# A fused RWKV block with a ternary feed-forward: attention weights cast from DRAM to DRAM, ternary weights prepared on ScalarE

## The chip, the cores and the metric

The kernel runs on all 8 cores of one Trainium2 chip. Each core takes one of the 8 sequences of the batch and a full copy of the weights; the cores don't talk to one another. The metric is device time in microseconds of the slowest core, and less is better.

## The reference, cut to what matters

For each sequence (8192 rows of 1024 numbers, fp32) the reference computes

```
xn  = layernorm(x)
out = x + attention_block(xn) + ternary_ffn(xn)

attention_block(x):                      # RWKV v4
  h = LN1(x), shifted by one row and mixed -> xk, xv, xr
  k, v, r = xk @ Wk, xv @ Wv, xr @ Wr
  x = x + (sigmoid(r) * wkv(k, v)) @ Wo  # wkv: an exponential-decay recurrence along the rows
  h = LN2(x), shifted and mixed -> xk, xr
  return x + sigmoid(xr @ cm_Wr) * (relu(xk @ cm_Wk)**2 @ cm_Wv)

ternary_ffn(x):
  return gelu(x @ T(W1).T + b1) @ T(W2).T + b2
  T(w) = clip(round(w / max(mean(|w|), 1e-8)), -1, 1)
```

The weights arrive in fp32. T(w) needs one pass over a matrix for the mean of the magnitudes, and a second one for the values -1, 0 and 1.

## The kernel before

The sequence is cut into 16 tiles of 512 rows (`NT`), held transposed: 128 partitions by 8 chunks of 512. Matmuls are bf16, in blocks of 8 (`block`), each block giving 128 x 512 fp32 in one of 8 PSUM banks. Weights lie in DRAM in rows of 128 partitions and stream through rings of SBUF slots: `ringA` (name `ra`) for the key, value and receptance weights `wkvr`, `ringC` (`rc`) for `cwr`, and `ringB` (`rb`) for all others (`wo`, `cwk`, `cwv`, `w1t`, `w2t`). `zdram` holds a bf16 copy of each matrix; a name with a z in front, such as `zcwk`, means that copy.

`fetch` loads a row of weights. The first time, GpSimd (POOL) issues a load that casts fp32 to bf16 into the slot, and SyncE (SP) writes the slot back to the copy; the slot is free when the matmuls and the write-back are done. From then on SP loads the bf16 copy.

A program in Python writes out the instruction order of each engine. `Lanes` weaves work on VectorE (DVE) and ScalarE (ACT), given as generators, between the matmul blocks: `advance` moves a position by a block's estimated time and lends the lanes a budget of DVE time; a lane with a low number goes first. `finish_lanes` empties all lanes at the end of a tile.

The ternary half runs four tiles behind the attention half (`LAG = 4`). The main loop, for tile t and f = t - 4:

```
if f >= 0: w1_stage(f)          # 32 blocks, gelu on ACT, from SBUF tile xk2
wo_stage(t), ln2_stats, ln2_apply
if f >= 0: w2_stage(f)          # 32 blocks, result added and stored
channel_stage(t)                # 32 cwk blocks, then 8 cwr and 32 cwv blocks,
                                # with kvr_group(t + 1) (3 blocks and the recurrence) woven in
finish_lanes()
```

So tiles 0 to 3 have no ternary matmuls. In them the ternary weights are prepared on DVE, in a lane of lowest rank (`EARLY`, number 5), in 64 blocks of 128 x 1024 fp32, 32 of each matrix. `tern_sum` (tiles 0 and 1) loads a block through POOL and sums magnitudes with a `tensor_reduce`. `tern_threshold` adds up over the partitions with a matmul and makes two thresholds. `tern_write` (tile 2 for `w1t`, tile 3 for `w2t`) loads each block again, makes one flag by a comparison (into `XC`), and the ternary value by a second operation from the block and the flag; POOL stores it to the copy. The fp32 blocks go through slots 5 and 6 of `ringB`, the results through slot 4; until tile 4 the ring itself has four slots (`NB_EARLY`), then seven.

Behind tile 15 the last three ternary tiles run alone: `load_xnf` loads the normalised rows of a tile to `xk2`, then come `w1_stage` and `w2_stage`.

Of the kernel before, what the change touches and what calls it, by code (L numbers as in the profile page):

```python
# [9 lines left out]
BF16 = mybir.dt.bfloat16  # L10
AF = mybir.ActivationFunctionType
# [48 lines left out]
class Lanes:  # L60


    def __init__(self):
        self.pos = 0.0
        self.budget = 0.0
        self.lanes = []

# [35 lines left out]

    def advance(self, ns, used=0.0):
        self.pos += ns
        self.budget += ns * 0.93 - used
        self.pump()


def build_program(t_total=T_TOTAL):  # L110
# [35 lines left out]
    for val, t in cst.items():  # L146
# [6 lines left out]
    thr = S("thr", [128, 4])  # L153
# [29 lines left out]
    tin = [ringB[NB_EARLY + 1].bitcast(F32), ringB[NB_EARLY + 2].bitcast(F32)]  # L183
    tout = ringB[NB_EARLY]
    tflag = [t.bitcast(BF16) for t in XC]
# [65 lines left out]

    def fetch(w, row):

        ring = RING.get(w, rB)
        i = ring.at % ring.n
        ring.at += 1
        slot = ring.slots[i]
        rows = slice(row * 128, (row + 1) * 128)
        sem = f"{ring.name}{i}"
        if (w, row) in zready:  # L260
            ready = dma("sync", sem, slot[:], zdram[w][rows, :], *ring.free[i], *zready[(w, row)])
            back = None
        else:
            ready = dma("gpsimd", f"G{sem}", slot[:], wdram[w][rows, :], *ring.free[i])
            back = dma("sync", f"W{sem}", zdram[w][rows, :], slot[:], ready)
            zready[(w, row)] = [back]
        return slot, ready, ring, i, back

    def release(unit, tok):
        ring, i, back = unit[2], unit[3], unit[4]  # L270
        ring.free[i] = [tok, back]
# [244 lines left out]
    tern = {"in": 0, "out": 0}  # L516
    ti_free = [None, None]
    to_free = [None, None]

    def tern_load(w, n, after):  # L520
        i = tern["in"] % 2
        tern["in"] += 1
        row, half = n // 2, n % 2
        tok = dma("gpsimd", f"TI{i}", tin[i][:], wdram[w][row * 128:(row + 1) * 128, half * 1024:(half + 1) * 1024],
                  ti_free[i], *after)
        return i, tok

    def tern_sum(w, base, lo, hi):
        nxt = tern_load(w, lo, ())
        for n in range(lo, hi):  # L530
            i, tok = nxt
            nxt = tern_load(w, n + 1, ()) if n + 1 < hi else None
            ti_free[i] = DVE(lambda v, i=i, n=n: v.tensor_reduce(  # L533
                out=acc[:, base + n:base + n + 1], in_=tin[i][:], axis=AX, op=ALU.add,
                apply_absolute_value=True), tok)
            tk["acc"] = ti_free[i]
            yield 1230.0
            yield -3500.0

    def tern_threshold(col, base):  # L540
        r = DVE(lambda v: v.tensor_reduce(out=tsum[:, col:col + 1], in_=acc[:, base:base + 32], axis=AX, op=ALU.add),
                tk["acc"])
# [3 lines left out]
        a = DVE(lambda v: v.tensor_scalar(out=thr[:, 2 * col:2 * col + 1], in0=pb[bk][:, 0:1],  # L546
                                          scalar1=1.0 / (E * FF), scalar2=1e-8, op0=ALU.mult, op1=ALU.max), m)
        bank_free[bk] = [a]
        b = DVE(lambda v: v.tensor_scalar_mul(out=thr[:, 2 * col + 1:2 * col + 2], in0=thr[:, 2 * col:2 * col + 1],
                                              scalar1=-0.5), a)  # L550
        tk[f"thr{col}"] = DVE(lambda v: v.tensor_scalar_mul(out=thr[:, 2 * col:2 * col + 1],
                                                            in0=thr[:, 2 * col:2 * col + 1], scalar1=0.5), b)
# [400 lines left out]
```

How the kernel before makes its waits and increments, by code:

```python
            def body(eng):  # L835
                for ws, fn, sem, by in st.ops[name]:
                    for s, v in ws:
                        eng.wait_ge(sems[s], v)
                    ins = fn(eng)
                    if sem is not None:
                        ins.then_inc(sems[sem], by)
```

## Time and profile before

| | us |
|---|---|
| median of 3 runs | 5688.98 |
| lowest run | 5688.87 |
| the profiled execution | 5679.41 |
| its span on core 0, the slowest | 5677.8 |
| spans of the 8 cores | 5663.2 to 5677.8 |
| busy in that span: TensorE (PE) | 4822.2 |
| VectorE (DVE) | 2894.2 |
| ScalarE (ACT) | 2032.5 |
| GpSimd (POOL) | 433.9 |

The profile follows core 0. Matmuls are pipelined, so a busy PE isn't yet PE at its peak. PE is the busiest engine over the whole span, but the early tiles differ from the later ones, so the table of stretches below is cut by stage. Engines run their own queues in order; a wait at the head of a queue holds all that stands behind it.

### The profile page before, as it was taken

Reading aid. Unit: us, or ns where it says so; the run is one execution under the profiler, and the core shown is the slowest. Engines: PE = TensorE matmul, PEld = TensorE weight load, DVE = VectorE, ACT = ScalarE, POOL = GpSimd, SP = SyncE. Lnnn points to the kernel's source line nnn. Section 1 sums busy time; section 2 is a strip of 40 time slices with the busy share of each in tenths; the row PEclk is TensorE's granted clock in tenths of the full one; section 3 lists DMA queues with packets and bytes.
Section 4 is the critical chain, followed back from the end, with each engine's and each line's share of the span. In section 5 each row is a group of like instructions: output and inputs, shape, how many; then the busy total and the mean of one; then the engine's idle time right before and its main releaser. Section 6 shows DMA issues by size and latency. Waiting matters only on the chain.

```text
span 5677.8 us, 63436 instructions; the slowest of 8 cores (5663.2 to 5677.8 us)
## 1 busy us (share of the span) xinstructions
PE 4822.2 (85%) x21486; PEld 2157.6 (38%) x21924; DVE 2894.2 (51%) x3300; ACT 2032.5 (36%) x3500; POOL 433.9 (8%) x808
## 2 busy tenths in 40 slices
PE   3556671845739999999999999999999999999998
PEld 1222230322314444444444444444444444444443
DVE  5634664756754646555555655555555564420111
ACT  2322420414313434343535344444344343433111
POOL 0000001011010000001010000000000000000111
PEclk9788895977969999999999999999999999999999
DMA  4565544555466564646464656555555555555665
GB/s 115 114 175 136 183 144 141 192 163 172 141 202 202 169 219 162 222 162 222 167 215 162 206 178 197 191 184 190 198 189 197 195 176 191 176 187 179 202 207 171
DMA packets 274636, 1021.41 MB, mean 180 GB/s; under 512 B 36240, under 2 KB 36240, under 8 KB 268176
## 3 DMA queue, kind: packets, MB, share of 16 engines
q1 hardware_dynamic: 195408, 704.80, 37.1%
q0 software_dynamic: 78912, 312.53, 18.8%
q8 instruction: 183, 3.00, 0.2%
q14 instruction: 133, 1.09, 0.1%
HBM read 916.52 MB, written 127.93 MB: 184 GB/s over the span
## 4 chain that ended last, share of the span: by engine, by line
PE 76%; DMA 10%; DVE 8%; issue 3%; ACT 2%; POOL 0%; SPq 0%; DVEq 0%; another core or an unknown queue 0%; ACTq 0%; POOLq 0%
PE pb L280 74%; DMA rb<-w2t 3%; DMA rb<-w1t 3%; DMA rb<-cwv 1%; DMA rb<-cwk 1%; DMA ra<-zwkvr 1%; DVE rb L565 1%; DVE acc L533 1%; PE pb L667 1%; DVE xr L365 1%; DVE W L463 1%; DVE TT L360 0%; DVE AB L471 0%; PE pb L328 0%; DVE AB L467 0%
## 5 line engine op out<-in xcount | busy, mean ns | idle before, releaser
L280 PE MATMUL pb<-xk,rb 128*128 128x512 bf16 x8031 | 1799.4, 382 | 296.3 <-DMA rb<-zw1t 110.3
L280 PE MATMUL pb<-big,rb 128*128 128x512 bf16 x8026 | 1791.2, 379 | 12.8 <-DMA rb<-cwv 4.2
L280 PEld LDWEIGHTS pb<-xk,rb 128*128 128x128 bf16 x8192 | 801.7, 98 | 1284.6 <-issue 345.3
L280 PEld LDWEIGHTS pb<-big,rb 128*128 128x128 bf16 x8192 | 801.6, 98 | 975.8 <-issue 12.9
L596 ACT ACTIVATE big<-pb,c_b1f 128x512 bf16<-128x512 f32 x512 | 349.2, 686 | 630.4 <-PE pb L280 613.1
L686 ACT ACTIVATE RC<-pb 128x512 f32<-128x512 f32 x512 | 299.6, 585 | 650.0 <-PE pb L280 638.6
L628 DVE SCALAR_TENSOR_TENSOR RO<-pb,c_b2f,RO 128x512 f32<-128x512 f32 x128 | 95.9, 750 | 620.9 <-PE pb L280 526.4
L280 PE MATMUL pb<-xk,ra 128*128 128x512 bf16 x1007 | 266.1, 409 | 142.2 <-DVE E L451 69.7
L688 ACT ACTIVATE big<-RC 128x512 bf16<-128x512 f32 x512 | 322.4, 630 | 48.4 <-ACT RC L686 1.8
L280 PE MATMUL pb<-att,rb 128*128 128x512 bf16 x1005 | 232.2, 390 | 121.8 <-DVE xn L651 118.6
L447 DVE SCALAR_TENSOR_TENSOR E<-W,wdec 128x512 f32<-128x512 f32 x128 | 96.2, 751 | 435.2 <-ACT W L441 430.3
L651 DVE TENSOR_TENSOR xn<-xn,pb 128x512 bf16<-128x512 bf16 x128 | 87.1, 687 | 423.0 <-PE pb L280 418.6
L280 PE MATMUL pb<-xr,rc 128*128 128x512 bf16 x1003 | 249.8, 390 | 53.6 <-DMA rc<-cwr 52.2
L280 PE MATMUL pb<-xv,ra 128*128 128x512 bf16 x1004 | 250.4, 390 | 11.0 <-DVE E L456 8.9
L722 DVE TENSOR_TENSOR RO<-pb,RC 128x512 f32<-128x512 f32 x128 | 88.2, 689 | 336.1 <-PE pb L280 325.8
L280 PE MATMUL pb<-xr,ra 128*128 128x512 bf16 x997 | 239.6, 380 | 1.2 <-issue 0.2
L655 ACT ACTIVATE TT<-xn 128x1024 bf16<-128x1024 bf16 x64 | 67.6, 1057 | 437.1 <-DVE xn L651 436.6
L700 ACT ACTIVATE RC<-pb 128x512 f32<-128x512 f32 x128 | 76.2, 595 | 398.5 <-PE pb L280 349.7
L454 ACT ACTIVATE E<-E 128x1024 f32<-128x1024 f32 x128 | 135.2, 1056 | 219.1 <-DVE E L451 219.1
L280 PEld LDWEIGHTS pb<-xk,ra 128*128 128x128 bf16 x1024 | 103.1, 103 | 284.6 <-issue 182.7
L443 DVE TENSOR_TENSOR_SCAN W<-wdec,carry,pb 128x512 f32<-128x512 f32 x128 | 163.5, 1278 | 91.8 <-PE pb L280 84.3
L280 PEld LDWEIGHTS pb<-att,rb 128*128 128x128 bf16 x1024 | 102.4, 100 | 249.7 <-issue 135.5
(103 smaller groups left out, 4238.2 us busy)
## 6 DMA issues: line engine op xcount, KB each, us to landing
rb<-zw1t SPq DMA_DIRECT2D x256, 512.0 KB, 4.2
rb<-zw2t SPq DMA_DIRECT2D x256, 512.0 KB, 3.8
rb<-zcwk SPq DMA_DIRECT2D x240, 512.0 KB, 4.7
rb<-zcwv SPq DMA_DIRECT2D x240, 512.0 KB, 5.2
ra<-zwkvr SPq DMA_DIRECT2D x120, 768.0 KB, 6.3
x<-xS POOLq DMA_DIRECT2D x16, 2048.0 KB, 13.9
rb<-w1t POOLq DMA_DIRECT2D x64, 512.0 KB, 5.9
resS<-RO POOLq DMA_DIRECT2D x128, 256.0 KB, 3.5
```

The lines of the kernel that those rows point to most:

```text
L280: tok = PE(lambda t, k=k: t.matmul(pb[bank][:], slot[:, col + k * 128:col + (k + 1) * 128], rhs[k], start=start and k == 0, stop=stop and ...
L443: p = DVE(lambda v: v.tensor_tensor_scan(out=W3[:, 0, 1:NT + 1], data0=w_b, data1=pb[kb][:], initial=carry[:, g, 0:1], op0=ALU.add, op1=AL ...
L447: d0 = DVE(lambda v: v.scalar_tensor_tensor(out=E3[:, 2, :], in0=W3[:, 0, 0:NT], scalar=wdec[:, g:g + 1], in1=W3[:, 0, 1:NT + 1], op0=ALU. ...
L454: ex = ACT(lambda s: s.activation(out=E3[:, 1:3, :], in_=E3[:, 1:3, :], func=AF.Exp), d0, d1)
L596: gel[m] = ACT(lambda s, m=m, bk=bk: s.activation(out=ck(big, m), in_=pb[bk][:], func=AF.Gelu, bias=cv["b1f"][:, m:m + 1]), tok, *big_free ...
L628: e1 = DVE(lambda v, r=r, c=c, bk=bk: v.scalar_tensor_tensor(out=RO[r][:], in0=pb[bk][:], scalar=cv["b2f"][:, c:c + 1], in1=RO[r][:], op0= ...
L651: ev = DVE(lambda v, c=c, bk=bk: v.tensor_add(ck(cur, c), ck(cur, c), pb[bk][:]), tok, xn_st[t])
L655: s = ACT(lambda s_, p=p: s_.activation(out=sq[:].rearrange("q a n -> q (a n)")[:, p * 1024:(p + 1) * 1024], in_=cur[:, p * 1024:(p + 1) * ...
L686: a1 = ACT(lambda s, i=i, bk=bk: s.activation(out=RC[i][:], in_=pb[bk][:], func=AF.Relu), tok, rl_free[i])
L688: sqr[m] = ACT(lambda s, i=i, m=m: s.activation(out=ck(big, m), in_=RC[i][:], func=AF.Square), a1, *big_free[m // 8])
L700: a1 = ACT(lambda s, i=i, bk=bk: s.activation(out=RC[i][:], in_=pb[bk][:], func=AF.Exp, scale=-1.0), tok, rl_free[i])
L722: e1 = DVE(lambda v, r=r, i=i: v.tensor_mul(RO[r][:], pb[bk][:], RC[i][:]), tok, a3, ro_free[r])
```

## The change

It has four parts. (1) `fetch` no longer casts. `cast` and `casts` issue 26 DMAs on POOL that read the fp32 weights in DRAM and write the bf16 copies in DRAM: ten (`wkvr` and `wo`) right behind the load of the first x, sixteen (`cwk`, then `cwr` with `cwv`) behind the first `ln0_apply`. Every fetch is then an SP load from the copy that waits for the cast's semaphore. (2) The magnitude sum is an ACT pass (`Abs` with `accum_out`, its bf16 output thrown away into `XC`); all 64 blocks of it belong to tile 1. (3) The ternary value is an ACT pass that multiplies by 1/mean and writes int8 (which rounds), and one DVE pass that clips the int8 to -1 and 1 and writes bf16 to `XC`, from where POOL stores it; `w1t` in tile 2, `w2t` in tile 3. The fp32 blocks have three slots. These steps aren't in a lane: `pace` runs one each time that the position has moved by 2700 ns (sums) or 5000 ns (writes), `pace_out` runs the rest at the tile's end. (4) Behind tile 15 `load_xnf(f + 1)` stands between `w1_stage(f)` and `w2_stage(f)`.

```diff
+    def pace(self, gen, every):
+        self.paced = [gen, every, self.pos]
+
+    def pace_out(self):
+        if self.paced is not None:
+            for _ in self.paced[0]:
+                pass
+            self.paced = None
+
     def advance(self, ns, used=0.0):
         self.pos += ns
+        while self.paced is not None and self.paced[2] <= self.pos:
+            self.paced[2] += self.paced[1]
+            if next(self.paced[0], None) is None:
+                self.paced = None
         self.budget += ns * 0.93 - used
         self.pump()
...
+    def cast(n, parts):
+        for w, lo, hi in parts:
+            rows = slice(lo * 128, hi * 128)
+            tok = dma("gpsimd", f"Z{n}", zdram[w][rows, :], wdram[w][rows, :])
+        for w, lo, hi in parts:
+            for row in range(lo, hi):
+                zready[(w, row)] = [tok]
+
+    CASTS = ([[("wkvr", i, i + 1)] for i in range(8)] + [[("wo", 2 * i, 2 * i + 2)] for i in range(2)]
+             + [[("cwk", 2 * i, 2 * i + 2)] for i in range(8)]
+             + [[("cwr", i, i + 1), ("cwv", 2 * i, 2 * i + 2)] for i in range(8)])
...
-        if (w, row) in zready:
-            ready = dma("sync", sem, slot[:], zdram[w][rows, :], *ring.free[i], *zready[(w, row)])
-            back = None
-        else:
-            ready = dma("gpsimd", f"G{sem}", slot[:], wdram[w][rows, :], *ring.free[i])
-            back = dma("sync", f"W{sem}", zdram[w][rows, :], slot[:], ready)
-            zready[(w, row)] = [back]
-        return slot, ready, ring, i, back
+        ready = dma("sync", sem, slot[:], zdram[w][rows, :], *ring.free[i], *zready[(w, row)])
+        return slot, ready, ring, i
...
+    def tern_blocks(w):
+        ahead = [tern_load(w, 0), tern_load(w, 1)]
+        for n in range(32):
+            if n + 2 < 32:
+                ahead.append(tern_load(w, n + 2))
+            yield n, ahead.pop(0)
+
+    def tern_sum(w, base):
+        for n, (i, tok) in tern_blocks(w):
+            o = n % 2
+            xc_free[o] = ti_free[i] = tk["acc"] = ACT(
+                lambda s, i=i, o=o, n=n: s.activation(out=tout[o][:], in_=tin[i][:], func=AF.Abs,
+                                                      accum_out=acc[:, base + n:base + n + 1]),
+                tok, xc_free[o])
+            yield 1
...
+    def tern_write(w, col):
+        for n, (i, tok) in tern_blocks(w):
+            o = n % 2
+            q = ACT(lambda s, i=i: s.activation(out=tq[i][:, 0:1024], in_=tin[i][:], func=AF.Copy,
+                                                scale=inv[:, col:col + 1]), tok, tk[f"inv{col}"])
+            c = DVE(lambda v, i=i, o=o: v.tensor_scalar(out=tout[o][:], in0=tq[i][:, 0:1024], scalar1=1.0, scalar2=-1.0,
+                                                        op0=ALU.min, op1=ALU.max), q, to_free[o], xc_free[o])
+            ti_free[i] = xc_free[o] = c
             row, half = n // 2, n % 2
             to_free[o] = dma("gpsimd", f"TO{o}",
-                             zdram[w][row * 128:(row + 1) * 128, half * 1024:(half + 1) * 1024], ov, g)
+                             zdram[w][row * 128:(row + 1) * 128, half * 1024:(half + 1) * 1024], tout[o][:], c)
...
+    casts(0, 10)
     ln.drain(ln.start(2, ln0_stats(0)))
     ln.drain(ln.start(2, ln0_apply(0)))
+    casts(10, N_CASTS)
...
+        if t == 1:
+            ln.pace(itertools.chain(tern_sum("w1t", 0), tern_sum("w2t", 32)), 2700.0)
         ev, s = wo_stage(t)
...
+        if t == 2:
+            tern_scale(0)
+            tern_scale(1)
+            ln.pace(tern_write("w1t", 0), 5000.0)
+        if t == 3:
+            ln.pace(tern_write("w2t", 1), 5000.0)
...
         finish_lanes()
-        if t == 1:
-            tern_threshold(0, 0)
-            tern_threshold(1, 32)
+        ln.pace_out()
 
     for f in range(max(n_tiles - LAG, 0), n_tiles):
-        if f > n_tiles - LAG:
-            load_xnf(f)
         w1_stage(f)
+        if f + 1 < n_tiles:
+            load_xnf(f + 1)
         w2_stage(f)
```

## Rows read from the trace of the kernel before

**Rows 1.** The page: the chain that ended last, by engine.

```profile
PE 76%; DMA 10%; DVE 8%; issue 3%; ACT 2%; POOL 0%; SPq 0%; DVEq 0%; another core or an unknown queue 0%; ACTq 0%; POOLq 0%
```

**Rows 2.** Stretches: us from:to, length, busy us, clock, DMA share, GB/s.

```profile
core 0: us, PE busy (x) PEld busy (x) DVE busy (x) ACT busy (x) POOL busy (x), PEclk, DMA share, GB/s
...
202.00:567.00 365.00, 218.74 (x844) 88.96 (x860) 165.51 (x185) 106.82 (x189) 30.39 (x58) 0.81 0.62 149
567.00:823.00 256.00, 191.71 (x841) 83.88 (x856) 172.89 (x192) 104.00 (x185) 13.74 (x26) 0.91 0.48 163
823.00:953.00 130.00, 0.17 (x1) 0.20 (x2) 51.31 (x44) 0.00 (x0) 22.20 (x42) 0.52 0.56 171
955.00:1201.00 246.00, 196.37 (x843) 85.33 (x860) 172.80 (x196) 102.06 (x181) 13.96 (x26) 0.92 0.48 155
...
2070.00:2362.00 292.00, 289.48 (x1317) 131.10 (x1343) 162.14 (x187) 126.67 (x219) 17.36 (x33) 1.00 0.57 189
```

**Rows 3.** PE in order of time: start, us, what [idle before, releaser].

```profile
75.75 3.57 PE L280 MATMUL pb<-xk,ra 128*128 128x512 bf16 x8 [41.49 <-DMA ra<-wkvr]
...
597.37 6.08 PE L280 MATMUL pb<-att,rb 128*128 128x512 bf16 x16 [20.03 <-DVE xn L651]
...
635.23 5.06 PE L280 MATMUL pb<-xk,rb 128*128 128x512 bf16 x12 [27.45 <-DVE xr L365]
...
1660.22 0.59 PE L280 MATMUL pb<-xk,rb 128*128 128x512 bf16 x1 [110.34 <-DMA rb<-zw1t]
```

**Rows 4.** Waits of PE from 0 to 1700 us: total, times, longest.

```profile
PE pb L544 <- DVE tsum L541: 131.3, 2, 130.2
PE pb L280 <- DVE xn L651: 118.6, 2, 98.6
PE pb L280 <- DMA rb<-zw1t: 110.3, 1, 110.3
...
PE pb L280 <- DVE E L451: 69.7, 26, 7.2
PE pb L280 <- DMA rc<-cwr: 52.2, 6, 10.3
```

**Rows 5.** Line 565, the second ternary pass, from 955 to 1201 us.

```profile
L565 DVE SCALAR_TENSOR_TENSOR rb<-rb,thr,XC x8: 1283/1284/1285, 1006.5 to 1198.4; 128x1024 bf16<-128x1024 f32 x8
```

**Rows 6.** Groups on DVE from 570 to 1660 us: busy us, mean ns, idle before.

```profile
L533 DVE TENSOR_REDUCE acc<-rb 128x1 f32<-128x1024 f32 x56 | 68.3, 1219 | 108.4 <-DMA rb<-w2t 59.4 <-DMA rb<-w1t 49.0
L562 DVE TENSOR_SCALAR XC<-rb,thr 128x1024 bf16<-128x1024 f32 x64 | 48.3, 755 | 147.5 <-DMA rb<-w1t 75.3 <-DMA rb<-w2t 72.2
```

**Rows 7.** DVE in order of time: the last mix of tile 0.

```profile
65.75 1.41 DVE L365 SCALAR_TENSOR_TENSOR xr<-TT,c_mr,hp 128x512 bf16<-128x512 f32 x2
```

**Rows 8.** The page: DMA queues, packets, MB, share of 16 engines' span.

```profile
q1 hardware_dynamic: 195408, 704.80, 37.1%
q0 software_dynamic: 78912, 312.53, 18.8%
```

**Rows 9.** The page: DMA issues, KB each, median us to landing.

```profile
x<-xS POOLq DMA_DIRECT2D x16, 2048.0 KB, 13.9
rb<-w1t POOLq DMA_DIRECT2D x64, 512.0 KB, 5.9
```

**Rows 10.** Groups on ACT from 0 to 1660 us.

```profile
L322 ACT ACTIVATE TT<-x 128x1024 bf16<-128x1024 f32 x24 | 24.0, 1046 | 3.3 <-DVE x L317 2.8
```

**Rows 11.** Stretches, columns as in rows 2: a dense one.

```profile
650.00:700.00 50.00, 46.65 (x215) 21.03 (x217) 33.86 (x40) 36.07 (x65) 3.70 (x7) 1.00 0.81 271
```

**Rows 12.** PE in order of time behind tile 15.

```profile
5190.79 55.42 PE L280 MATMUL pb<-xk,rb 128*128 128x512 bf16 x251
...
5433.81 58.00 PE L280 MATMUL pb<-xk,rb 128*128 128x512 bf16 x251 [9.69 <-DMA xk<-xnS]
```

**Rows 13.** Waits of PE from 5180 us to the end.

```profile
PE pb L280 <- DMA xk<-xnS: 30.0, 3, 10.5
```

**Rows 14.** Waits of POOL from 0 to 2000 us.

```profile
POOL resS L212 <- DVE RO L725: 593.5, 36, 31.1
```

More of the change, by code:

```diff
@@ L1 @@
+import itertools
 import numpy as np
@@ L10 @@
 BF16 = mybir.dt.bfloat16
+I8 = mybir.dt.int8
 AF = mybir.ActivationFunctionType
@@ L250, in build_program, with casts @@
     zready = {}
+    def cast(n, parts):
[8 more added lines that the diff above has]
+             + [[("cwr", i, i + 1), ("cwv", 2 * i, 2 * i + 2)] for i in range(8)])
+    def casts(lo, hi):
+        for n in range(lo, hi):
+            cast(n, CASTS[n])
     def fetch(w, row):
@@ L513, in build_program, with tern_load, tern_scale @@
     xc_at = {"n": 0}
-    tern = {"in": 0, "out": 0}
-    ti_free = [None, None]
+    ti_free = [None] * 3
     to_free = [None, None]
-    def tern_load(w, n, after):
-        i = tern["in"] % 2
-        tern["in"] += 1
+    tern = {"at": 0}
+    def tern_load(w, n):
+        i = tern["at"] % 3
+        tern["at"] += 1
         row, half = n // 2, n % 2
         tok = dma("gpsimd", f"TI{i}", tin[i][:], wdram[w][row * 128:(row + 1) * 128, half * 1024:(half + 1) * 1024],
-                  ti_free[i], *after)
+                  ti_free[i])
         return i, tok
[L528 to L542, printed above, removed]
+    def tern_blocks(w):
[12 more added lines that the diff above has]
+            yield 1
+    def tern_scale(col):
+        r = DVE(lambda v: v.tensor_reduce(out=tsum[:, col:col + 1], in_=acc[:, 32 * col:32 * col + 32], axis=AX,
+                                          op=ALU.add), tk["acc"])
         bk = short_bank()
@@ L774, in build_program @@
     finish_lanes()
-    EARLY = [[(tern_sum, "w1t", 0, 0, 16)],
-             [(tern_sum, "w1t", 0, 16, 32), (tern_sum, "w2t", 32, 0, 32)],
-             [(tern_write, "w1t", 0, 0, 32)],
-             [(tern_write, "w2t", 1, 0, 32)]]
-    def tern_run(jobs):
-        for part, w, base, lo, hi in jobs:
-            yield from part(w, base, lo, hi)
     for t in range(n_tiles):
@@ L789, in build_program @@
             rB.n = NB_RING
-            rB.free[NB_EARLY] = [to_free[0], to_free[1]]
-            rB.free[NB_EARLY + 1] = [ti_free[0]]
-            rB.free[NB_EARLY + 2] = [ti_free[1]]
+            xc_free[:] = to_free
+            for i in range(3):
+                rB.free[NB_EARLY + i] = [ti_free[i]]
         apply0 = None
```

46 lines of the change are left out of this document (12 added, 34 removed).

## The prediction

> **What bounds the kernel now.** I read the chain of waits first: TensorE (PE) holds three quarters of it [rows 1]. Then I asked where PE isn't busy, with a table of stretches cut at the stage borders that PE's order of time shows [rows 2]. Its last row is the healthy case, a tile with the work of both halves: 170 blocks of 8 matmuls in 292 us, 1.72 us a block, PE busy for 289. Before tile 4 it is otherwise. `wo_stage` of tile 0 begins at 202 us, of tile 1 at 567, of tile 2 at 955, and the first ternary layer at 1660.22 [rows 2, 3]. An attention-only tile holds 106 blocks, 182 us of PE work; four of them took 1458 us. The list of PE's waits says why [rows 4]: 131.3 us behind the sum of the magnitudes (130.2 of it at once, at the end of tile 1), 118.6 behind the output addition `xn` (98.6 in tile 2 and 20.0 in tile 1 [rows 3]) and 110.3 behind `rb<-zw1t` at the start of tile 4. All of these are one thing. Ternary work that didn't fit beside the tile is emptied into VectorE's (DVE's) queue by `finish_lanes` at the tile's end, ahead of what PE needs next. In the stretch 823 to 953 PE has one matmul and DVE is 39% busy: even the drain isn't limited by DVE's arithmetic, but by loads into two buffers [rows 2]. Of tile 2's 32 ternary blocks 8 were done beside the tile [rows 5] and 24 at its end. Tile 0 has a second trouble: weights are loaded with a cast, written back from the ring's slot, and only then is the slot free; 52.2 us behind `rc<-cwr` alone [rows 4].
>
> **Part 1, the drains.** The change takes both DVE passes (755 and 1284 ns for 64 blocks [rows 5, 6]) and the 1219 ns sum [rows 6] out of the lane that is drained, and paces all steps by position, so that they have been queued when the tile's blocks have. The stalls of 20.0 + 130.2 + 98.6 + 110.3 = 359 us go. What is late next is worked out tile by tile, each from the start of its `wo_stage` to the next.
>
> *A tile without ternary work.* Tile 1 ran from 567 to 823; less its stall of 20.0 that is 236 us: 16.5 for `wo_stage`, 32 to the first cwk block (27.45 of it PE's wait for the second norm's chain [rows 3], which the change leaves alone), and 188 from 635.23 on, by blocks 63 for cwk and 125 for the rest.
>
> *Tile 0.* Takes 236 us too, if its weights come in time. Its start moves: the first matmul waited until 75.75 for the cast load [rows 3], while its input was ready when the last mix ended, 65.75 + 1.41 = 67.2 [rows 7]. I take 6 of these 8.5 us, the rest for a first load of x with casts behind it. `wo_stage` of tile 0 at 196, of tile 1 at 432.
>
> No row shows a cast from DRAM to DRAM. Its price comes from the queues [rows 8]: q1 (no casts) moved 704.8 MB in 37.1% of 5677.8 us, 335 GB/s; q0 moved 312.5 MB in 18.8%, 1067 us, of which the 285.2 MB that aren't casts cost 851 at q1's pace. 216 us are left for 27.3 MB of casts, 126 GB/s of result. Both sides now lie in DRAM, so I take that as the fast end and half of it as the slow one, and work with the fast one, the only one with a row. In POOL's order stand x (13.9 us [rows 9], so there at 16), wkvr and wo 8.4 MB, the store of xn and the load of the next x 3.1 MB, cwk 8.4 MB, cwr with cwv 10.5 MB; beside them some 10 MB are read back. At 126 GB/s wkvr and wo are done near 84 us, cwk between 160 and 190 and all near 275. They are needed from 67, 196, 244 and 307 us on, the last at about 415. So the casts hide, with 30 us to spare at the tightest place. Of POOL's own work the store of xn and the load of x stand behind ten casts, which end well before that x is wanted at about 160 us. At half pace the last pieces land near 490 and tile 0 ends some 75 us late.
>
> *Tile 1.* Takes 64 magnitude sums on ScalarE (ACT), one in 2.7 us of position. One such pass (1024 elements a row from fp32) costs 1046 ns [rows 10], 67 us beside the tile's 104 [rows 2]: 171 of 236, so it fits, but not always at once. Dearer are the transfers: 64 blocks of 512 KB are 33.5 MB, with the tile's own weights, x and results 66. A dense stretch of the trace moved 271 GB/s at a share of 0.81 [rows 11]; all engines full, that is 335. About 7 loads fall into `wo_stage` and the second norm, 20 into cwk (22.5 MB: 83 us at 271, 67 at 335) and 37 into the rest (38.3 MB: 141 us, or its own 125). With the 48.5 us ahead of cwk that is 241 to 273. A load lands after 5.9 us [rows 9], and the three slots allow for 3 x 2.7 - 1.05 = 7.1, a thin margin, so I stay near the upper end: 265.
>
> *Tiles 2 and 3.* Take 32 scalings on ACT each (33 us) and 32 clips on DVE. A clip from int8 isn't in the trace; the nearest rows are the compare from fp32 to bf16, 755 ns, and the sum's 1219 [rows 6]. The first is an operation of the same kind, one input and constants, so I take 0.75 us: 24 us, or 39 at the other end. Tile 2 before held 8 old blocks (8 x 2.04 = 16.3 us of DVE) and took 246 us against 236 [rows 2, 5], 0.6 us for each of DVE's. 24 us then cost 14. The clip waits for ACT in DVE's queue, and behind it stand the recurrence's steps, for whose PSUM banks PE waits already (69.7 us in 26 waits [rows 4]); for this I add 6: 256 us. The bounds are +5 a tile, if DVE's idle third [rows 2] takes most of it, and +45, if a clip costs 1.22 and the waits as much again.
>
> ACT's pass is 0.3 us longer than DVE's compare of the same block [rows 6, 10], and a rule speaks to that. The Trainium skill (ScalarE: Activation LUTs, Rules for kernel authors) wants multiplications and the like on VectorE, not on ScalarE. Per operation the rows agree; but beside tile 1 DVE was busy for 173 us and ACT for 104 [rows 2]. Were the rule to hold for the tile too, the longer pass would lose 32 x 0.29 us in each of two tiles and the time would be 19 us more, 5218.
>
> *The sum.* 196 + 236 + 265 + 256 + 256 = 1209 for the first ternary layer, against 1660: 451 us. It then starts behind a busy PE and saves the slow start that its kind shows after a wait (58.0 against 55.4 us [rows 12]), 2 us.
>
> **Part 2, the last three tiles.** `load_xnf` moves from ahead of `w1_stage` to behind the one before. PE waited three times for `xk<-xnS`, 30.0 us [rows 13], and then ran its 32 blocks more slowly than 55.4 us, by up to 2.6 [rows 12]: 7 in all. The load now has all of `w2_stage` (55 us) to land. What is new is that POOL stands at `w1_done` ahead of the first two loads of results; with 1 MB in front of them they come some 10 us into `w2_stage`, where the first addition wants them after 6.9, and the second PSUM bank covers 6.9 more. If that cover failed, 3 us would be lost three times. Gain 37 us.
>
> **Part 3, nothing.** A slot is released without a write-back, and the steady tiles 4 to 15 keep their instructions.
>
> Total 451 + 2 + 37 = 490 us off 5677.8: a span of 5188, with 1.6 us around it 5189.4. The profiled execution's 5679.4 lies 9.6 us below the median of 5688.98; on the scale of the median the time is 5199.
>
> **The rivals.**
> - *Casts at half pace.* That both ends lie in DRAM speaks for it; that q0's 126 GB/s was already reached among other transfers speaks against. It decides from about 1.3 times my price on; +75 us: 5275. Chance 0.15.
> - *The queues wait for one another.* POOL holds the ternary loads behind each store of results, and waited 593.5 us for `RO` in 36 waits [rows 14]; if a load comes late, ACT stands, with it all evictions, and then PE. Against it: the load is issued some 7 us ahead. 5 us for each of 8 stores in three tiles: +120, 5320. Chance 0.15.
> - *All of it hides.* 240 us a tile in tiles 1 to 3: 57 us less, 5142. For it: DVE and ACT have a third and more of each tile idle. Chance 0.15.
> - *The other side: a cast from DRAM to DRAM that isn't spread.* The page reckons with 16 DMA engines [rows 8]; no row shows that a copy between two flat areas of DRAM uses all of them, and it might go to one or a few. One engine gives 126/16 = 8 GB/s, 3.5 ms for all casts, of which tile 0 hides 0.4: some 8.2 ms in all. It decides the sign when the casts take about 900 us, under four engines. Against it: the areas keep their 128 rows in the access pattern, as those of the loads do. It is also the case in which the change doesn't do what it says, casts that come earlier than the old loads. Chance 0.05, of it 0.04 slower and 0.01 within 2%.
>
> **How the numbers follow.** My own case has 0.5: 5150 to 5260, from the bounds of tiles 1 to 3 without their worst coincidence. The range for 8 in 10 takes in the all-hidden case with some room below it, and both late ones up to their prices: 5115 to 5320. Faster by over 2% (under 5575; about what a measurement here can tell from no change) are all cases but the last: 0.95; within 2% 0.01; slower 0.04.
>
> **What would show it.** Right: the first ternary layer starts near 1210; no PE wait of more than a few us for `tsum`, `zw1t` or `xk<-xnS`; a DMA share above 0.75 in tile 1. Wrong, by the step: long waits of PE for `rb<-zcwk`, `rc<-zcwr` or `rb<-zcwv` in tile 0 (casts); ACT waiting for `rb<-w1t` and PE for ACT in tile 1 (loads); DVE waiting for ACT ahead of its clips, with longer waits of PE for `E`, in tiles 2 and 3; a clip near 1.2 us.

## The result, and the profile after

The changed kernel takes 5447.65 us in the median (5442.37 to 5451.92, 4 runs), 241 us less than before; the ratio is 0.9575, with a 95% interval of 0.9552 to 0.9598. The forecast was 5199, a gain twice as large, and 5447.65 lies outside its range. In some runs the cores of one die stood at a lower granted clock; all times and stages below are of undisturbed runs, or, for the seventh, ninth and tenth experiment, of the undisturbed die of the profiled run.

The profiled execution took 5451.92 us, its span 5450.4 on core 0: 227.4 less than the span before. Where they came from is read off PE's order of time, as in [rows 3, 12]. The columns are start, length, what, idle time before and its releaser; these are the first key block of tile 0, `wo_stage` of tiles 0, 1, 2 and 3, the first ternary layer, and the first layer behind tile 15. Each row is of a window of a few us, which cuts its length.

```profile
143.79 0.59 PE L307 MATMUL pb<-xk,ra 128*128 128x512 bf16 x1 [33.04 <-DVE xr L392]
...
353.25 3.02 PE L307 MATMUL pb<-att,rb 128*128 128x512 bf16 x8
...
595.38 4.91 PE L307 MATMUL pb<-att,rb 128*128 128x512 bf16 x22 [2.59 <-DVE att L509]
...
886.93 3.41 PE L307 MATMUL pb<-att,rb 128*128 128x512 bf16 x10 [2.59 <-DVE att L509]
...
1180.52 3.03 PE L307 MATMUL pb<-att,rb 128*128 128x512 bf16 x9 [2.58 <-DVE att L509]
...
1471.70 1.67 PE L307 MATMUL pb<-xk,rb 128*128 128x512 bf16 x6
...
5000.72 1.46 PE L307 MATMUL pb<-xk,rb 128*128 128x512 bf16 x6
```

Beside the forecast's terms:

| us | forecast | after | over |
|---|---|---|---|
| `wo_stage` of tile 0 begins | 196 | 353.2 | 157 |
| tile 0 | 236 | 242.1 | 6 |
| tile 1 | 265 | 291.6 | 27 |
| tile 2 | 256 | 293.6 | 38 |
| tile 3 | 256 | 291.2 | 35 |
| first ternary layer begins | 1209 | 1471.7 | 263 |
| from there to the end of tile 15 | 3529 | 3529.0 | 0 |
| behind tile 15 | 450 | 449.7 | 0 |

So 188.5 us were saved ahead of the first ternary layer instead of 451, and the other two terms, 2 and 37, came as forecast (3530.6 and 487.0 before). All of the miss lies in five numbers. They are those of core 0, the slowest core; over the eight cores tile 1 took 281.4 to 291.6 (284.2 in the mean), tile 2 293.5 and tile 3 287.4 in the mean, and `wo_stage` of tile 1 began at 595.3 in the mean. Where a run below is set beside the changed kernel, its slowest core stands against this core 0, and where that misleads the means are given too. The stretches say what the early tiles look like; columns as in [rows 2].

```profile
0.00:96.00 96.00, 0.00 (x0) 0.00 (x0) 2.97 (x14) 1.70 (x3) 5.75 (x15) 1.00 0.92 126
144.00:353.00 209.00, 63.59 (x198) 23.56 (x201) 85.41 (x88) 30.24 (x53) 1.72 (x4) 0.64 0.90 121
353.00:595.00 242.00, 195.14 (x843) 85.42 (x857) 156.25 (x177) 106.14 (x189) 4.90 (x9) 0.91 0.42 133
...
738.00:887.00 149.00, 120.95 (x513) 51.99 (x522) 90.92 (x100) 87.63 (x161) 22.68 (x43) 0.93 0.80 240
887.00:1180.00 293.00, 206.56 (x845) 88.13 (x861) 177.09 (x215) 135.91 (x217) 39.55 (x74) 0.85 0.62 197
...
5000.70:5450.40 449.70, 440.06 (x2008) 200.29 (x2047) 47.54 (x66) 89.11 (x129) 53.42 (x100) 1.00 0.64 207
```

In the first 96 us hardly any engine computes while the DMA engines are 92% busy; up to 353 PE is busy for 30% with the DMA engines at 0.90. Tile 0 then runs at a share of 0.42, in 242 us, close to the 236 of a tile without ternary work; the later part of tile 1 stands at 0.80, and tile 2 is slow at 0.62. The last row is the new tail, 440 of 449.7 us busy. PE's waits from 0 to 1500 us (total, times, longest) answer to [rows 4]:

```profile
PE pb L335 <- DVE TT L331: 136.1, 3, 98.4
PE pb L307 <- DMA ra<-zwkvr: 119.2, 6, 27.6
PE pb L307 <- DVE xr L392: 116.6, 4, 33.0
...
PE pb L577 <- DVE tsum L574: 28.1, 2, 27.3
...
PE pb L307 <- DMA rb<-zcwk: 5.9, 1, 5.9
```

The four stalls of the drains, 359 us, are gone. The wait for `tsum` that is left stands where the other tiles wait for `xr`, in the second norm, and takes its place. New are 98.4 us for the first sums of x and 119.2 for `zwkvr`. Behind tile 15 PE waits for nothing at all; in [rows 13] it was 30.0.

**The start.** The waits of ACT and DVE up to 145 us lead back to a small load, the last of the 13 vectors of constants:

```profile
ACT L253 <- DMA c_b1f<-b1f: 91.7, 1, 91.7
...
DVE wdec L254 <- ACT wdec L253: 91.5, 1, 91.5
```

The DMA view shows why. Its first two lines are of 20 to 80 us (queue: packets, MB, share of 16 engines), the others of 0 to 400 us (busy tenths in slices of 10 us; issues, KB each, median us to landing).

```profile
q0 software_dynamic: 381, 6.65, 99.8%
q1 hardware_dynamic: 381, 0.01, 0.7%
...
DMA  7999989972000699999999999999899973004100
...
ra<-zwkvr SPq DMA_DIRECT2D x8, 768.0 KB, 42.0
x<-xS POOLq DMA_DIRECT2D x2, 2048.0 KB, 11.7
...
c_b1v<-b1v SPq DMA_DIRECT2D x1, 4.0 KB, 1.6
c_b2v<-b2v SPq DMA_DIRECT2D x1, 4.0 KB, 31.9
...
c_mr<-mr SPq DMA_DIRECT2D x1, 4.0 KB, 82.0
...
c_b1f<-b1f SPq DMA_DIRECT2D x1, 16.0 KB, 70.1
```

q0 is the queue of the DMAs that POOL issues, q1 that of SP's; the engines serve both. Each queue got 381 packets in these 60 us, as if the engines took one from q0, one from q1, and so on. The Trainium skill (DMA: Bandwidth & Descriptors, Queues, rings and completion order) says that an engine goes round its queues packet by packet, and the equal counts agree. But the packets aren't alike. By the trace's records of single packets, those of the casts are 208 of 24,576 bytes (median 3.5 us), 47 of 32,768 (4.7 us) and 126 of 4; those of the vectors 335 of 32 bytes and 46 of 4. So a vector's packet seems to wait for a whole cast packet each time: a vector of 4 KB is 128 packets, 8 for each engine, 8 x 3.5 us make 28 us, and `c_b1v`, `c_b2v` landed after 1.6 and 31.9 us and the two behind them after 55.3 and 78.2. x itself landed after 11.6 us (13.9 forecast); the last vector came at 91.6, the last of the ten casts at 90.3. From 100 to 130 us the DMA engines then did nothing, since the other sixteen casts stand behind the first norm in POOL's queue. And when they ran, `zwkvr` paid the same toll: a load is 128 rows of 6,144 bytes, 8 packets for each engine, and 8 x 4.5 us of cast packets make 36 us; the six loads issued between 151 and 274 us landed after 36.7 to 57.8, 42.0 in the median, the casts' 32,768-byte packets taking 4.5 us each from 150 to 330 us.

**Tiles 1 to 3.** Waits of ACT from 595 to 887 us and of DVE from 887 to 1471:

```profile
ACT XC L567 <- DMA rb<-w1t: 40.6, 9, 13.4
ACT XC L567 <- DMA rb<-w2t: 24.8, 15, 3.1
...
DVE XC L589 <- ACT rb L587: 91.4, 33, 18.1
DVE XC L589 <- DMA zw1t<-XC: 26.7, 2, 20.1
```

and the groups of the new steps in the same stretches (busy us, mean ns, idle before):

```profile
L567 ACT ACTIVATE XC<-rb 128x1024 bf16<-128x1024 f32 x64 | 67.0, 1047 | 65.7 <-DMA rb<-w1t 40.6 <-DMA rb<-w2t 24.8
...
L567 ACT ACTIVATION_READ_ACCUMULATOR XC<-rb 128x1 f32 x64 | 11.9, 186 | 0.0
...
L587 ACT ACTIVATE rb<-rb,inv 128x1024 int8<-128x1024 f32 x64 | 72.7, 1137 | 52.6 <-DMA rb<-w1t 26.8 <-DMA rb<-w2t 25.8
...
L589 DVE TENSOR_SCALAR XC<-rb 128x1024 bf16<-128x1024 int8 x64 | 44.1, 688 | 148.7 <-ACT rb L587 91.4 <-DMA zw1t<-XC 26.7 <-ACT hp L376 11.2
```

The operations cost about what they were priced at: the sum 1047 ns (forecast 1046), the scaling 1137 (1046), the clip 688 (750). What was not is the waiting: 65 us of ACT for loads in tile 1, and 91 us of DVE, standing at a clip until ACT has scaled the block, in tiles 2 and 3.

### The profile page after: what moved, and what is told of

It reads as the page before. It is cut to its first block, busy times and chain, and to the rows that moved or that the text cites. A ratio compares the mean times of both kernels' runs of the same rounds, so it can differ in the third digit from the quotient of the medians.

```text
span 5450.4 us, 63472 instructions; the slowest of 8 cores (5429.6 to 5450.4 us)
## 1 busy us (share of the span) xinstructions
PE 4817.4 (88%) x21486; PEld 2157.9 (40%) x21924; DVE 2728.5 (50%) x3170; ACT 2161.8 (40%) x3692; POOL 419.9 (8%) x790
## 4 chain that ended last, share of the span: by engine, by line
PE 80%; DVE 6%; DMA 6%; ACT 3%; issue 3%; another core or an unknown queue 2%; DVEq 0%; POOL 0%; ACTq 0%; POOLq 0%; SPq 0%
PE pb L307 78%; DMA ra<-zwkvr 2%; DMA rb<-w1t 2%; DMA rb<-w2t 1%; DVE xr L392 1%; ACT RC L707 1%; ACT rb L587 1%; PE pb L688 1%; ACT XC L567 0%; DVE xk L392 0%; PE pb L355 0%; PE pb L692 0%; DVE TT L387 0%; DVE XC L589 0%
## 5 line engine op out<-in xcount | busy, mean ns | idle before, releaser
L307 PE MATMUL pb<-xk,ra 128*128 128x512 bf16 x1008 | 273.3, 417 | 239.3 <-DMA ra<-zwkvr 119.2
L387 DVE TENSOR_TENSOR TT<-hp 128x1024 f32<-128x1024 bf16 x128 | 156.1, 1219 | 44.0 <-ACT hlast L382 42.1
L229 POOL DMA_DIRECT2D outS<-RO x128 | 69.7, 545 | 1388.5 <-DVE RO L653 1289.0
```

The lines of the kernel that those rows point to most:

```text
L307: tok = PE(lambda t, k=k: t.matmul(pb[bank][:], slot[:, col + k * 128:col + (k + 1) * 128], rhs[k], start=start and k == 0, stop=stop and ...
L387: t = DVE(lambda v: v.tensor_sub(tc, h[:, :, 1:NT + 1], h[:, :, 0:NT]), ready, tk.get("mixed"))
```

## The experiments

The theory for the start was that long cast packets delay the small ones. Its rivals: the old fetch would have been as good, and POOL's queue holds x back. For tiles 1 to 3 the theory was loads in the first and DVE's wait for ACT in the others; its rivals were the passes themselves, the loads in all three, and again the queue.

**1. Casts wait for the vectors**

```diff
-            tok = dma("gpsimd", f"Z{n}", zdram[w][rows, :], wdram[w][rows, :])
+            tok = dma("gpsimd", f"Z{n}", zdram[w][rows, :], wdram[w][rows, :], tk["const"])
```

> The first ten casts wait until the 13 small vector loads have landed; all else as in the changed kernel. Turns theory (each DMA engine alternates between the two queues packet by packet, and a cast's packets are long, so the vectors land only when the casts are over, at 91 us): VectorE's first sum of x starts near 18 us instead of 93.8, the first key block near 70 instead of 143.8; the wkvr loads still take some 36 us each while the casts run, so wo_stage of tile 0 begins near 280 instead of 353 and the time is about 5375 (73 us less). Rival (the start is held by x itself, which shares bandwidth with the casts): the sum of x still starts later than 60 us and the time stays within 30 us of 5447.

Measured: 5380.8 and 5385.5, some 65 us less than the changed kernel. PE's first key block in order of time, and PE's first wait from 0 to 600 us, on core 6:

```profile
66.53 3.57 PE L307 MATMUL pb<-xk,ra 128*128 128x512 bf16 x8 [33.05 <-DVE xr L392]
```
```profile
PE pb L307 <- DMA ra<-zwkvr: 110.8, 6, 28.6
```

The first block comes 77 us earlier, and PE's wait for the first sums of x falls from 98.4 to 21.2: the vectors are shown as the cause of those 77. `wo_stage` of tile 0 begins at 267.2. Tile 0 takes 272.1, with 26.3 us of PE's waits for `zwo`, so the toll on the loads stays.

**2. Short runs**

```diff
-            tok = dma("gpsimd", f"Z{n}", zdram[w][rows, :], wdram[w][rows, :])
+            step = min(1024, COLS[w] // 2)
+            for a in range(0, COLS[w], step):
+                tok = dma("gpsimd", f"Z{n}", zdram[w][rows, a:a + step], wdram[w][rows, a:a + step])
```

> Each cast is cut by columns, so that no contiguous run in DRAM is longer than 2 KB of result; order, bytes and waits as in the changed kernel. Turns theory: vectors and wkvr loads get their turn often; vectors land before 40 us, a wkvr load takes about 10 us instead of 36, the recurrence groups come every 13 to 15 us instead of 25, wo_stage of tile 0 begins near 215 and the time is 5300 to 5330. Bandwidth theory (casts fill the engines, and what runs beside them is slowed by its bytes): the groups stay at 20 us or more, wo_stage of tile 0 begins after 310, the time is 5400 to 5450. If short runs make the casts themselves much slower, PE waits for zcwk and zcwv in tile 0 would show it.

Measured: 5347.7, 5355.4 and 5363.2; ratio 0.9407 (0.9384 to 0.9431). The two DMA queues from 20 to 80 us, PE's wait up to 503 us, and stretches:

```profile
q0 software_dynamic: 3216, 5.89, 92.6%
q1 hardware_dynamic: 1265, 1.61, 11.6%
```
```profile
PE pb L309 <- DMA ra<-zwkvr: 23.5, 3, 8.9
```
```profile
280.00:345.00 65.00, 48.71 (x190) 19.70 (x189) 25.61 (x32) 34.42 (x63) 1.65 (x3) 0.87 0.99 203
345.00:502.00 157.00, 124.27 (x545) 53.64 (x543) 94.68 (x104) 50.02 (x89) 3.81 (x7) 0.91 0.39 129
```

Packets of 2,048 bytes instead of 24,576 take 173 ns each, and q0 moves 5.89 MB in 92.6% of 60 us, 106 GB/s of engines that do nothing else, against 111 with the long ones: for each byte, shorter packets cost the casts next to nothing, and q1 gets through. `wo_stage` of tile 0 begins at 221.0 and of tile 1 at 502.6 (595.4 with long packets). Tile 1 doesn't begin at the forecast's 432: the engines are full until 345 us, and tile 0 takes 281.6. The waits in tile 0, from 221 to 503 us, say what PE and DVE stood for:

```profile
PE pb L337 <- DVE TT L333: 21.5, 1, 21.5
PE pb L309 <- DMA rb<-zcwk: 13.2, 4, 4.5
```
```profile
DVE TT L327 <- DMA x<-xS: 50.4, 1, 50.4
```

DVE stands 50 us for the x of tile 2. POOL issued its load at 296.3, behind the last cast (283.5), and it landed 78.5 us later, at 374.9, 9 us behind that cast (365.9).

**3. The old fetch**, tiles 1 to 3 as changed

```diff
+        if (w, row) in zready:
+            ready = dma("sync", sem, slot[:], zdram[w][rows, :], *ring.free[i], *zready[(w, row)])
+            back = None
+        else:
+            ready = dma("gpsimd", f"G{sem}", slot[:], wdram[w][rows, :], *ring.free[i])
+            back = dma("sync", f"W{sem}", zdram[w][rows, :], slot[:], ready)
+            zready[(w, row)] = [back]
```

> The casts from DRAM to DRAM are undone (the first fetch casts into the ring and writes back, as before); ternary work and the last three tiles stay as changed. If my finding holds that this part of the change loses time: wo_stage of tile 1 begins near 547 (567 before, less the 20 us stall behind it) instead of 595, and the time is about 5400. If the casts gain by themselves and tiles 1 to 3 lose all of it: later than 595 and 5460 or more.

Measured: 5408.65, 39 us less than the changed kernel. `wo_stage` begins at 202.0 for tile 0 and 566.9 for tile 1, as before the change [rows 2], since tile 0 still takes 364.8. So the new casts as they were built cost 28 us up to tile 1 on the slowest cores, 38 in the mean of eight. The expectation had 20 us less up to tile 1; they didn't come.

**4. In tiles 1 to 3, the load of the next x and the store of xn through SP's queue**

```diff
-        xn_st[j] = dma("gpsimd", f"XN{j % 2}", xnS[j], cur[:], tn)
+        eng, q = ("sync", "Q") if 2 <= j <= 4 else ("gpsimd", "")
+        xn_st[j] = dma(eng, f"XN{j % 2}{q}", xnS[j], cur[:], tn)
...
-            tk[f"x{j + 1}"] = dma("gpsimd", "X", x[:], xS[j + 1], ts)
+            tk[f"x{j + 1}"] = dma(eng, "X" + q, x[:], xS[j + 1], ts)
```

> In tiles 1 to 3 the store of xn and the load of the next x (3 MB) go through SyncE's queue instead of GpSimd's, where the ternary loads and stores stand behind them. Queue theory: PE's waits of 11.6 us (tile 1), 22.2 (tile 2) and 20.8 (tile 3) near the end of the cwk blocks go, those tiles take 270 to 280 instead of 291 to 294, the time is about 5400. Rival (the 3 MB have to be moved anyhow and bandwidth is short there): less than 15 us gained, 5435 or more. Or SyncE, which now stands waiting for VectorE ahead of the weight loads, makes PE wait for rb<-zcwk: slower than 5447.

Measured: 5447.4 to 5460.7, ratio 0.9579 (0.9556 to 0.9601): no difference. Tiles 1 to 3 took 289.4, 287.2 and 284.0 on core 0, 2 to 7 us less; in the mean of eight cores tile 1 took 4 us more, tiles 2 and 3 took 5 and 3 less. (Tile 0, which the edit leaves alone, took 263.4 on core 0, with a granted clock of 0.80 to 0.81 from 460 us on, where the changed kernel had 0.97 to 0.98, and 239 to 242 on cores 2 to 7.) PE's waits of 22.2 and 20.8 us for the first norm in tiles 2 and 3 are down to 2.4, but 19.4 us for `zcwk` are new there. So POOL's queue isn't what holds tiles 1 to 3 with this x and xn; the edit brought a wait of its own, and what a move without one would give isn't shown. The x of tile 2, which is loaded in tile 0, still went through POOL.

**5. Both starts**, the edits of 1 and 2 together

```diff
+                tok = dma("gpsimd", f"Z{n}", zdram[w][rows, a:a + step], wdram[w][rows, a:a + step], tk["const"])
```

> Both edits of the start together: the casts wait for the vectors, and are cut into runs of at most 2 KB. If the two losses of the start add up: first sum of x near 18 us, first key block near 67, groups of the recurrence every 13 us, wo_stage of tile 0 near 195 (221 with short runs alone). The casts still need the engines until about 350 us, so the cwk blocks of tile 0 stay slow (84 us with short runs alone, 61 undisturbed) and wo_stage of tile 1 begins at 475 to 485 instead of 502.6: about 5335. If the casts' total, some 250 us at 110 GB/s, is what ends tile 0: no earlier than 500, 5355.

Measured: 5353.9 and 5370.0, ratio 0.944 (0.9414 to 0.9466), no better than short runs alone. `wo_stage` of tile 0 begins at 193.8, where the forecast had 196, and tile 0 takes 323.4. A stretch of core 7, the waits of PE and DVE from 194 to 517 us, and the issue of tile 2's x:

```profile
194.00:345.00 151.00, 89.72 (x369) 37.47 (x366) 61.34 (x73) 63.63 (x113) 13.22 (x25) 0.79 0.99 156
```
```profile
PE pb L337 <- DVE TT L333: 61.3, 1, 61.3
```
```profile
DVE TT L327 <- DMA x<-xS: 89.5, 1, 89.5
```
```profile
314.86 0.55 POOL L229 DMA_DIRECT2D x<-xS  x1
```

The DMA engines are full until 345 again, and still at 0.96 and 0.87 in the next two 15 us. The load of tile 2's x could have been issued at 269, when DVE was done with the x before; POOL came to it at 314.9, behind the last cast, and it landed at 389.5, 7 us behind that cast (382.2). PE stood 61.3 us for it, of the 87 that tile 0 is over 236, and 16.7 for `zcwk`. So once the vectors and `zwkvr` get through, tile 0 is held by what stands behind or beside the casts, most of all by x in POOL's queue, and that lasts as long as the casts do.

**6. The clip one block behind its scaling**; `finish` holds the clip on DVE and its store

```diff
+        pend = None
+        for n in range(32):
+            i, tok = loads.pop(0)
+            q = ACT(lambda s, i=i: s.activation(out=tq[i][:, 0:1024], in_=tin[i][:], func=AF.Copy,
+                                                scale=inv[:, col:col + 1]), tok, tk[f"inv{col}"])
+            if pend is not None:
+                finish(*pend)
+            if n + 2 < 32:
+                loads.append(tern_load(w, n + 2))
+            pend = (n, i, n % 2, q)
+            yield 1
+        finish(*pend)
```

> From the changed kernel; the clip of a ternary block is put into VectorE's queue one step later (5 us of position), behind the next scaling on ACT, so VectorE should find the int8 ready. Theory that tiles 2 and 3 (293.6 and 291.2 us against 236 without ternary work) lose by VectorE's wait for ACT: the 91.4 us of that wait nearly go, the tiles take 265 to 275, the time is 5405 to 5425. Rival (the wait only stands where VectorE would have waited anyway, and late loads or ACT itself hold the tiles): less than 10 us a tile, 5430 to 5450.

Measured: 5395.4 and 5402.0. Tiles 2 and 3 took 266.8 and 263.4 instead of 293.6 and 291.2. DVE's wait from 884 to 1415 us, which was 91.4:

```profile
DVE XC L588 <- ACT rb L599: 31.3, 16, 5.2
```

Same instructions, same bytes, 27 and 28 us less a tile (27 and 25 in the mean of eight cores): what cost them was DVE standing at the clip.

**7. Passes without loads** (only the first two ternary blocks are loaded, and all passes work on these)

```diff
+        if tern["at"] > 2:
+            return i, ("TI%d" % (i % 2), 16)
```

> From the changed kernel; only the first ternary blocks are loaded, all later passes work on two blocks that are there already (so the ternary weights are wrong); every ACT pass, clip and store stays. Transfer theory (tiles 1 to 3 are held by ternary loads that come late): tile 1 falls from 291.6 to about 250, tiles 2 and 3 from 293.6 and 291.2 to about 260, the time is about 5345. ACT theory (the passes delay evictions and the recurrence in ACT's queue): the tiles stay over 275, 5410 or more.

Measured: spans of 5383.4 to 5389.6 on cores 4 to 7. On core 4 tiles 1, 2 and 3 took 247.5, 285.9 and 280.6. Beside core 0 of the changed kernel tile 1 loses 44 of its 291.6, and tiles 2 and 3 some 8 to 11. But core 0 was the longest there: between the means (249.0 on cores 4 to 7 against 284.2) tile 1 loses 35, and the others 10 and 6.

**8. Loads without passes** (each pass on 8 columns of 1024)

```diff
-                lambda s, i=i, o=o, n=n: s.activation(out=tout[o][:], in_=tin[i][:], func=AF.Abs,
+                lambda s, i=i, o=o, n=n: s.activation(out=tout[o][:, 0:8], in_=tin[i][:, 0:8], func=AF.Abs,
```

(and so for the scaling and the clip)

> From the changed kernel; all ternary loads and stores stay, but each ACT pass and clip works on 8 columns instead of 1024 (so the ternary weights are wrong): 0.2 us of ACT instead of 1.06 to 1.15. Transfer theory: tile 1 stays at 280 or more, tiles 2 and 3 at 275 or more. ACT theory: tile 1 near 250, tiles 2 and 3 near 245, the time is about 5310. If loads and passes each cost a part, this run and the one without loads together give some 55 us for tile 1 and as much for tiles 2 and 3 each.

Measured: 5396.5; tiles 276.2, 272.2 and 270.4. Tile 1 is slow with loads alone (272.0 in the mean, so 12 less than with the passes). Tiles 2 and 3 keep a good part too, where the short clip still stands behind ACT's scaling and that behind the load; this run doesn't part loads from coupling there, and run 10 does.

**9. Short runs and the late clip together**, the edits of 2 and 6

```diff
+                tok = dma("gpsimd", f"Z{n}", zdram[w][rows, a:a + step], wdram[w][rows, a:a + step])
...
+                finish(*pend)
```

> Both repairs together: casts in runs of at most 2 KB, and the clip one step behind its scaling. One works at the start (92 us gained), the other in tiles 2 and 3 (27 us each), so they should add up: wo_stage of tile 1 near 502, tiles 2 and 3 near 266, about 5300. If the casts of the start leave something behind that tiles 2 and 3 need, or the tiles fall back to 290: 5340 or more.

Measured: 5301.47, with spans of 5280.3 to 5298.8 on cores 4 to 7 of the profiled run. On core 4 the first ternary layer begins at 1301.5 and tiles 0 to 3 take 272.9, 279.7, 264.6 and 263.3: the two gains add up.

**10. The late clip without loads**, the edits of 6 and 7

```diff
+        if tern["at"] > 2:
+            return i, ("TI%d" % (i % 2), 16)
...
+                finish(*pend)
```

> The late clip, and only the first ternary blocks loaded (the ternary weights are wrong): what is left in tiles 2 and 3 when neither VectorE's wait for ACT nor a late load holds them is the passes' own cost. My sum put that at 14 us over the tile of 236 to 242, so 250 to 256. If the passes delay the recurrence by more than that in ACT's queue, over 262, and the loads cost next to nothing on top of late clips (265).

Measured: spans of 5331.3 to 5336.6 on cores 4 to 7. Stretches of core 4, tiles 1 to 3:

```profile
600.00:848.00 248.00, 192.72 (x841) 83.22 (x858) 156.79 (x178) 168.00 (x313) 6.60 (x13) 0.93 0.42 137
848.00:1103.00 255.00, 197.03 (x846) 85.80 (x864) 176.48 (x215) 135.33 (x217) 23.22 (x43) 0.91 0.50 161
1103.00:1353.00 250.00, 195.36 (x840) 84.74 (x858) 173.69 (x206) 134.68 (x216) 23.21 (x43) 0.91 0.50 164
```

With no loads, and with no clip right behind its scaling, tiles 2 and 3 take 254.9 and 250.4: 19 and 14 us over the 236 of a tile without ternary work, for all passes and stores.

**11. Two slots for the sums**

```diff
+    def two_slots(w):
+        tern["n"] = 2
+        ahead = [tern_load(w, 0)]
...
+            if n + 1 < 32:
+                ahead.append(tern_load(w, n + 1))
```

> The magnitude sums of tile 1 get two slots instead of three, so a load is issued one step later; bytes and passes stay. Bandwidth theory (tile 1 is held by 66 MB at 240 to 255 GB/s): tile 1 stays at 285 to 300. Lookahead theory (a load's landing time isn't covered by the slots): a step then takes at least (6 + 1.2) / 2 = 3.6 us instead of 2.7 and every wait for a load grows; tile 1 over 315.

Measured: 5497.54; tile 1 took 332.9, 41 us more (45 between the means of eight cores). ACT's waits there, 44 us more than the 65.4 with three slots:

```profile
ACT XC L576 <- DMA rb<-w1t: 56.3, 19, 15.3
ACT XC L576 <- DMA rb<-w2t: 53.2, 24, 6.8
```

Here the tile pays nearly all that ACT waits for a load more; in run 7, 65 us of such waits less gave 35 to 44 back. Behind the sum in ACT's queue stand the evictions that PE waits for.

**12. Four slots for the sums**, on top of run 9

```diff
-    XC = [S(f"XC{i}", [128, NT]) for i in range(2)]
+    XCW = S("XC0", [128, 2 * NT])
...
+    def four_slots(w):
+        tern["n"] = 4
+        ahead = [tern_load(w, n) for n in range(3)]
...
+                lambda s, i=i, n=n: s.activation(out=tin[i][:], in_=tin[i][:], func=AF.Abs,
```

> The kernel of the run with short runs and the late clip, and beside it a fourth slot for the 64 magnitude sums of tile 1 (their dummy output goes back into the slot itself, which sets the two small output buffers free for a slot). Look-ahead theory: two slots made tile 1 some 41 us longer than three (332.9 against 291.6), because a block that lands after more than its slots cover stops ScalarE, and all evictions behind it; a fourth slot covers 3 times 2.7 us of position and takes at least half of the 32 us that loads still cost in that tile (279.7 there, 247.5 where nothing is loaded): 250 to 264 for tile 1, 16 to 30 us off the time, 5271 to 5286. Bandwidth theory: the tile moves the same bytes with the engines busy for 0.8 and more of it, so that a fourth slot only queues more: tile 1 at 275 to 285 and a time of 5295 to 5306. The other tiles stay: tile 0 near 273, tiles 2 and 3 near 264.

Measured: 5293.93, 5301.91 and 5317.9, ratio 0.931 (0.9223 to 0.9396). Tile 1 took 271.4 to 278.9 on the eight cores, 274.7 in the mean (279.7 to 284.8 and 282.3 on cores 4 to 7 of run 9), and ACT, here on core 2, still waits:

```profile
ACT rb L578 <- DMA rb<-w1t: 32.5, 9, 15.5
```

This is the outcome that the bandwidth theory named: from three slots on, more look-ahead gives some 8 us, and not clearly in the total. (The passes write fp32 in place here, and take 1043 to 1046 ns as before.) That bandwidth is the limit isn't shown by it, since the engines were at 0.80. Runs 9 and 12 are the fastest, and both beat the kernel before and the changed one.

## Why the prediction was wrong in size and right in direction

**Right.** The drains' stalls, 359 us, are gone. Steady tiles (2 us) and tail (37) came out to the microsecond on every core (3529.0 to 3529.1 and 449.7 to 449.8 us), the tail by the cause given: no wait for `xk<-xnS`. The passes have the durations of their nearest rows, and a cast from DRAM to DRAM uses all engines: 111 and 116 GB/s of result (17.83 MB in 85.1% of 180 us, run after, 150 to 330 us) against a forecast of 126 and a slow end of 63. The rival on the other side, a cast that isn't spread, didn't come.

**The step that failed: tile 0, "So the casts hide, with 30 us to spare at the tightest place", with "`wo_stage` of tile 0 at 196".** 163 of the 263 us (157 and 6). It treated the queues as if they shared bandwidth by bytes. They took turns by packets, and the casts' packets are four to eight times as long as those of the casts in the kernel before (4,096 and 6,144 bytes by the trace's packet records). So whoever stands beside the casts waits, not the casts: 13 vectors until 91 us (run 1), each `zwkvr` load for some 42 us (run 2). Short packets bring `wo_stage` of tile 0 from 353 to 221, and with the vectors ahead of the casts too it is at 193.8, where the forecast had 196 (run 5): the 157 us are waits of small transfers beside casts. The vectors weren't a term of the sum at all; in the kernel before nothing of that length stood in their way, and the 4 KB ones landed after 2.0 to 10.7 us. The signs that the forecast named for the casts, waits for `zcwk`, `zcwr` or `zcwv` in tile 0, didn't show it (5.9 us), because tile 0 had been held back until the casts were over.

When tile 0 does begin as early as forecast, it takes 281.6 (run 2) and 323.4 (run 5) and not 236, so "the casts hide" is wrong there as well. Two terms were off. One is the length of the casts: at 106 to 111 GB/s 27.3 MB take 246 to 258 us of all engines, not 216; and the loads beside them were put at 10 MB, 30 us at 335 GB/s, while in run 2 q1 moved 17.75 MB in 18.5% of the first 345 us, 64 us. That is 64 to 76 us more: the engines are full until 345, and the last cast landed at 366 and 382 (330 in the changed kernel), not 275. The other is the order in POOL's queue. The forecast looked at the x behind the first ten casts, and not at tile 2's x, which stands behind all of them: it landed just behind the last cast, and PE waited 21.5 and 61.3 us for its sums. The rival of half pace had the right direction for tile 0 (late, +75) by a cause that isn't there.

**Tile 1, "so I stay near the upper end: 265".** Right mechanism, wrong size: 291.6 on core 0, 284.2 in the mean. Loads cost it 35 us between the means, 44 against core 0 (run 7), passes 12 (run 8); the term had 29 for both. The dense stretch of [rows 11] gave 271 GB/s over 50 us, and the tile held 240 at a share of 0.80 over 149. Three slots cover 7.1 us in the mean, and the loads landed after 7.0 to 7.3 in the median, so about half of them came later than that. Fewer slots make it much worse, a fourth hardly better (runs 11, 12).

**Tiles 2 and 3, "for this I add 6: 256 us".** The term was named and mis-sized: DVE's wait for ACT costs 27 and 28 us a tile (run 6). The 14 for the clips themselves stands (19 and 14 in run 10). Missing altogether were their 32 loads: 12 and 13 us (run 6 less run 10). The three parts and 236 give the 293.6 and 291.2 that were measured, but they are differences of these runs, so that is no check; taken the other way round (runs 7 and 10) the loads are 8 and 11 and the wait 31 and 30. ACT's longer pass is within the 14 to 19; what costs is that two engines in order take turns at each block. The rule of the Trainium skill (ScalarE: Activation LUTs, Rules for kernel authors), which was weighed there at 19 us more, wasn't tried by itself.

**Open.** Why some 26 us of tile 1 remain with four slots (274.7 against 249.0 without loads) isn't parted further. In the changed kernel's tile 1, 19 of ACT's 65 us of waits come in three waits around the load of x, behind which three ternary loads landed after 19.5 to 26.0 us; but with x on SP's queue ACT waited as long (65.7 in run 4). The prediction's rival, ternary loads held behind POOL's wait for a result store, shows in the trace of tile 1 and is small there: such loads were issued up to 5 us after their slot came free, the others within 1.3, and ACT waited 7 us behind them. No run took these stores away. Less volume there (sums spread over two tiles) wasn't tried. Nor was a start in which tile 2's x doesn't stand behind the casts, or in which the casts neither wait nor fill the engines until 345.

## What to carry to other kernels

Price a large background transfer not by its own bandwidth alone but by what it does to the small ones beside it: look up its packet length, and multiply by the packets of each load that must pass it; cut the runs short where both must move. Look also at what is issued behind it in the same queue: a load that the next stage needs waits there until the last piece of the background is done. When a block passes from one in-order engine to another, queue the second step one block late, or each wait holds all that stands behind it. And charge every moved load to the stage that receives it, in bytes and in slots, also where it is only 32 blocks.

## What the hardware showed that was not expected

- Two DMA queues on the same engines got equal counts of packets (381 and 381 in 60 us) with bytes of 6.65 and 0.01 MB. A 4 KB vector took 82.0 us to land beside casts of 24,576-byte packets, and 1.6 when first in line.
- A cast from DRAM to DRAM cost nearly the same per byte with short and long packets: 111 and 116 GB/s of result with 24,576 and 32,768 bytes (3.5 and 4.5 to 4.7 us a packet), 106 with 2,048 (173 ns).
- A sum taken along on ACT has a second instruction, ACTIVATION_READ_ACCUMULATOR, 186 ns for each of the 64 passes, 11.9 us in tile 1.
- The clip from int8 to bf16 took 688 ns for 1024 elements a row, less than the compare from fp32 (755 [rows 6]); the scaling from fp32 to int8 took 1137, more than the 1047 of `Abs` to bf16.
